# A four-block gated network on eight cores: repeated waits left out, waits in another order, no wait carriers, and a new order of all stages

## The edit

Each engine remembers the highest count that it has waited for on each semaphore, and leaves out a wait that this covers. In many stages the waits stand in another order, and the wait for one-off loads is moved behind or ahead of the others. The empty carriers on VectorE are gone, with their semaphore. `ORDER` is replaced from end to end; the set of stages, their instructions and `WARM` stay as they were. The diff, cut: the same replacement of `wait_ge` by `if new(...): wait_ge` is made in some 30 more places.

```diff
@@ ORDER: the whole list is replaced; the stretch of A1 and F1, before
-c.w2a A1.rstd:1 A1.pT:0 w2b A1.norm:1 A1.cpT:0 A1.scale:0 A1.xT:1 A1.out:0 A1.cxT:1 w2c A1.res:0 A1.s:1 c.w2c
-F1.stats:0 A1.max:1 F1.stats:0 A1.exp:1 F1.stats:0 d.simn F1.rstd:0 d.simn A1.pT:1 A1.scale:1 w3sim A1.cpT:1 F1.norm:0
-A1.out:1 A1.scale:1 k3 F1.norm:0 A1.res:1 c.k3 F1.norm:0 c.w3sim F1.stats:1 g.k3q0 F1.stats:1 F1.stats:1 F1.norm:0
-F1.rstd:1 f3q0 F1.norm:0 F1.norm:0 g.k3q1 d.t1 F1.xT:0 w2b c.f3q0 F1.norm:1 F1.cxT:0 g.k3q2 F1.gu0:0 F1.norm:1
-F1.norm:1 F1.gu1:0 g.k3q3 F1.norm:1 F1.tanh:0 F1.norm:1 f3q2 g.k2q2 F1.silu:0 w3a c.f3q2 w3a g.units F1.norm:1
-F1.silu:0 F1.xT:1 F1.gu0:1 F1.cxT:1 c.w3a F1.silu:0 g.k2q3 f3q1 c.w2b F1.silu:0 w3c F1.tanh:1 F1.silu:0 F1.silu:0
-c.f3q1 F1.silu:1 c.w3c F1.gu1:1 F1.silu:0 F1.silu:1 F1.hT:0 F1.chT:0 d.t2 F1.silu:1 F1.out:0 w3b F1.res:0 F1.silu:1
...
@@ ORDER: the same stretch, after
+F0.r2:1 F0.o0:1 F0.r1:1 g.k2q1 F0.r2:1 F0.o0:1 d.t1 A1.s:0 g.k2q2 F0.o1:1 F0.r3:1 F0.o1:1 A1.max:0 g.k2q3 F0.r3:1
+F0.o2:1 A1.exp:0 F0.scale:1 F0.o2:1 d.simn d.simn A1.scale:0 F0.scale:1 F0.o3:1 F0.o3:1 w2a F0.res:1 A1.stats:1 w2a
+A1.scale:0 A1.stats:1 A1.stats:1 d.simn c.w2a A1.rstd:1 A1.norm:1 A1.pT:0 d.simn A1.xT:1 A1.cpT:0 d.t2 A1.cxT:1 w2c
+A1.s:1 A1.out:0 c.w2c w3sim A1.max:1 A1.res:0 A1.exp:1 F1.stats:0 A1.pT:1 A1.scale:1 w2b F1.stats:0 A1.scale:1
+A1.cpT:1 F1.stats:0 d.biases c.w3sim F1.rstd:0 k3 A1.out:1 c.k3 F1.norm:0 A1.res:1 g.k3q0 F1.norm:0 F1.stats:1
+F1.norm:0 g.k3q1 F1.stats:1 f3q0 F1.norm:0 F1.stats:1 F1.norm:0 F1.rstd:1 F1.norm:0 c.f3q0 F1.xT:0 f3q1 g.k3q2
+F1.norm:1 F1.cxT:0 F1.gu0:0 g.k3q3 c.f3q1 F1.norm:1 w2b F1.tanh:0 F1.norm:1 F1.norm:1 F1.gu1:0 F1.norm:1 w3a F1.silu:0
+w3a F1.norm:1 F1.silu:0 F1.xT:1 F1.gu0:1 F1.cxT:1 c.w3a F1.silu:0 c.w2b w3c F1.silu:0 F1.tanh:1 F1.silu:0 F1.gu1:1
+F1.silu:0 c.w3c F1.silu:1 F1.silu:0 F1.silu:1 F1.hT:0 f3q2 F1.chT:0 F1.silu:1 c.f3q2 F1.out:0 w3b F1.res:0 F1.silu:1
...
+VECTOR_LAST = {(k, t): max(ORDER.index((f"{k}.n{q}", t)) for q in NORMED_BY_VECTOR)
+               > max(ORDER.index((f"{k}.n{q}", t)) for q in NORMED_BY_POOL) for k in SUBTRACTED for t in range(TILES)}
...
-        s_carry = sem("wait_carrier")
         block = stack.enter_context(nc.Block())
 
         def helpers(eng):
 
+            seen = {}
+
+            def new(semaphore, count):
+
+                if seen.get(semaphore.name, 0) >= count:
+                    return False
+                seen[semaphore.name] = count
+                return True
 
             def full(stage, t=None):
                 bank = banks[FILLS[stage]]
-                eng.wait_ge(bank.full, bank.order[stage, t])
+                if new(bank.full, bank.order[stage, t]):
+                    eng.wait_ge(bank.full, bank.order[stage, t])
                 return bank
 
             def free(stage, t=None):
                 bank = banks[FILLS[stage]]
-                if bank.order[stage, t] > 1:
+                if new(bank.drained, bank.order[stage, t] - 1):
                     eng.wait_ge(bank.drained, bank.order[stage, t] - 1)
                 return bank
 
             def drained(stage, t=None):
                 bank = banks[FILLS[stage]]
-                eng.wait_ge(bank.drained, bank.order[stage, t])
+                if new(bank.drained, bank.order[stage, t]):
+                    eng.wait_ge(bank.drained, bank.order[stage, t])
 
             def wait(name, n=0):
-                eng.wait_ge(events[name], n + 1)
-
-            return full, free, drained, wait
+                if new(events[name], n + 1):
+                    eng.wait_ge(events[name], n + 1)
+
+            return full, free, drained, wait, new
...
                 bank = banks[FILLS[stage]]
                 if k == "A0":
+                    drained("A0.xT", t)
                     drained(f"a{q}")
-                    drained("A0.xT", t)
+                    free(stage, t)
                     wait("mask_ready")
-                    pe.wait_ge(s_ones, 2)
-                    free(stage, t)
+                    if new(s_ones, 2):
+                        pe.wait_ge(s_ones, 2)
                     mm(bank.tile[:, 0:SB], xT[:, t, :], A0[:, q * SB:(q + 1) * SB], stop=False)
                     last = mm(bank.tile[:, 0:SB], ones_b[:, 0:P], mask_rows[:, :, :].rearrange("p h c -> p (h c)"),
                               start=False)
                 elif k == "A2":
-                    wait("spread_k2", SPREAD[f"g.k2q{q}", None])
                     drained("A2.q", t)
                     free(stage, t)
+                    wait("spread_k2", SPREAD[f"g.k2q{q}", None])
                     last = mm(bank.tile[:, 0:SB], qT[:, t, :],
                               spread["k2"][:, q * HB:(q + 1) * HB, :].rearrange("p h c -> p (h c)"))
                 else:
-                    drained(f"f3q{q}")
                     drained("A3.xT", t)
                     free(stage, t)
+                    drained(f"f3q{q}")
                     last = mm(bank.tile[:, 0:SB], xT[:, t, :], A3[:, q * SB:(q + 1) * SB])
                 filled(last, bank)
 
             def turn_probs(k, group, t):
 
                 hi = CUTS[GROUPS[group][1] - 1][1]
-                for q in range((hi - 1) // SB + 1):
-                    if q in NORMED_BY_POOL:
-                        wait(f"normed_{k}_pool", NORMED_POOL[f"{k}.n{q}", t])
-                    else:
-                        wait("normed_" + k, NORMED_VECTOR[f"{k}.n{q}", t])
+                needed = range((hi - 1) // SB + 1)
+                by_pool = [NORMED_POOL[f"{k}.n{q}", t] for q in needed if q in NORMED_BY_POOL]
+                by_vector = [NORMED_VECTOR[f"{k}.n{q}", t] for q in needed if q in NORMED_BY_VECTOR]
+                if by_vector and VECTOR_LAST[k, t]:
+                    wait("normed_" + k, max(by_vector))
+                wait(f"normed_{k}_pool", max(by_pool))
+                if by_vector:
+                    wait("normed_" + k, max(by_vector))
                 turn(f"{k}.p{group}", t, pr[:, t, :], group)
...
             def attend(k, group, t):
 
+                bank = banks[FILLS[k + ".out"]]
+                B = B0 if k == "A0" else B23[k]
+                drained(f"{k}.p{group}", t)
                 if group == "a" and k != "A0":
                     free(k + ".out", t)
-                bank = banks[FILLS[k + ".out"]]
-                B = B0 if k == "A0" else B23[k]
                 drained(("bT" if k == "A0" else "w" + k[1]) + group)
-                drained(f"{k}.p{group}", t)
...
             def f2_combT(t):
 
-                pe.wait_ge(s_ident_b, 1)
-                pe.wait_ge(s_padding, 6)
                 wait("comb_ready", t)
                 bank = free("F2.combT", t)
+                if new(s_ident_b, 1):
+                    pe.wait_ge(s_ident_b, 1)
+                if new(s_padding, 5):
+                    pe.wait_ge(s_padding, 5)
                 filled(pe.transpose(bank.tile[:, 0:P // 2].bitcast(BF16),
                                     comb[:, t, :, :].rearrange("p n e -> p (n e)"), ident_b[:, :]), bank)
 
...
             def after(step):
 
-                dve.wait_ge(s_dve, step)
-
-            def carry():
-
-                dve.sem_inc(s_carry, 1)
+                if new(s_dve, step):
+                    dve.wait_ge(s_dve, step)
 
             def taken_out(ins, bank):
...
                 n = link(dve.bn_stats(stat[:, t, :], x[:, t, :]))
                 yield
                 after(n)
-                carry()
                 n = link(dve.bn_aggr(mv[:, t, :], stat[:, t, :]))
                 yield
                 after(n)
...
             def add_scaled(k, t):
 
+                bank = full(k + ".out", t)
                 after(scale_done[k, t])
-                add_out(k, sc[:, t, 3:4], t)
+                taken_out(residual(t, bank.tile[:, 0:D], sc[:, t, 3:4]), bank)
...
             def take_best(values, n, t):
 
-                carry()
                 step = link(dve.max(out=best[:, t, :], in_=values))
                 yield
                 after(step)
                 step = link(dve.tensor_copy(taken[n][:, t, 0:n], best[:, t, 0:n]))
                 yield
                 after(step)
-                carry()
                 step = link(dve.match_replace(out=left[:, t, 0:values.free_size()], in_to_replace=taken[n][:, t, :],
                                               in_values=values, imm_value=TAKEN))
                 yield
@@ -1487,7 +1534,8 @@
...
```

More of the change, by code:

```diff
@@ L90 @@
[L90 to L104, removed]
@@ L115 @@
[L115 to L129, removed]
@@ L130 @@
[L130 to L139, removed]
+cT d.cstats d.cstats d.cstats g.ctx d.ctx A0.stats:0 A0.stats:0 A0.stats:1 k0 A0.stats:0 A0.stats:1 c.cT A0.rstd:0
@@ new lines @@
+A0.cb:0 A0.s2:1 c.bTa bTb A0.m2:1 A0.gate:1 A0.m3:1 c.bTb A0.gate:1 d.wsum A0.out:0 A0.tanh:1 A0.i1:1 d.wsum A0.out:0
+A0.n1:1 A0.e2:1 A0.up:1 A0.silu:1 g.ident A0.e3:1 A0.oa:0 g.units d.wsum bTc A0.up:1 A0.i0:1 c.bTc A0.i3:1 A0.n0:1
```

(113 more changed lines are left out.)

56 lines of the change are left out of this document (34 added, 22 removed).

## The program it belongs to

```python
for i in range(4):                      # layer i: attention A_i, feed-forward F_i
    x = x + tanh(g_xattn[i]) * A_i(layernorm(x), context)
    x = x + tanh(g_ffn[i]) * F_i(layernorm(x))
# A0: 16 heads of 64, masked context, with a parallel SwiGLU part; A1: one head, no weights
# A2, A3: 16 heads of 8, with projections
# F0: top-1 of 8 experts, 128 -> 256 -> 128; F1: ternary weights, 8-bit activations, 512 inner
# F2: grouped top-4 of 16 experts of 64, and shared ones of 128; F3: a dense layer and a picked low-rank one
```

## The kernel as it stood

| | us |
|---|---|
| median of 3 runs | 132.09 |
| the profiled execution, its own time | 132.24 |
| its span on the slowest core (core 3) | 130.5 |
| spans of the eight cores | 127.6 to 130.5 |
| TensorE busy, slowest core | 113.2 (87%) |
| VectorE busy | 88.1 (68%) |
| ScalarE busy | 61.9 (47%) |
| GpSimd busy | 36.9 (28%) |
| mean granted TensorE clock, core 3 | 0.974 |
| mean granted TensorE clock, core 6 (127.6 us) | 1.000 |

### Its profile

The page is one execution under the profiler, slowest core; times in us unless marked ns, Lnnn a source line. Parts: engine busy times, 40 slices in busy tenths (PEclk is TensorE's granted clock), DMA queues, the critical chain, the costliest instruction groups (busy, mean ns, idle before and its releaser), DMA issues.

```text
span 130.5 us, 2667 instructions; the slowest of 8 cores (127.6 to 130.5 us)
## 1 busy us (share of the span) xinstructions
PE 113.2 (87%) x839; PEld 96.1 (74%) x839; DVE 88.1 (68%) x347; ACT 61.9 (47%) x238; POOL 36.9 (28%) x66
## 2 busy tenths in 40 slices
PE   6769999999999999767987789889989897879771
...
DVE  1441875894655457589859589945999969982641
...
PEclk9999999999999999995599999999999999999999
...
DMA packets 2389, 8.14 MB, mean 62 GB/s; under 512 B 507, under 2 KB 1224, under 8 KB 1992
## 3 DMA queue, kind: packets, MB, share of 16 engines
...
## 4 chain that ended last, share of the span: by engine, by line
PE 55%; DVE 21%; ACT 8%; DMA 5%; issue 5%; POOL 3%; SPq 1%; DVEq 0%; ACTq 0%
PE psum_S L405 21%; PE psum_O L405 19%; PE psum_T L405 6%; DMA pack_wq<-in_w_wq 5%; PE psum_T L413 5%; DVE mx L1356 4%; DVE pr L1363 2%; ACT pr L941 2%; PE psum_X L405 2%; DVE rs L1371 1%; DVE x L1331 1%; PE psum_X L528 1%; DVE pr L1383 1%; ACT B L900 1%; POOL pr L1105 1%
## 5 line engine op out<-in xcount | busy, mean ns | idle before, releaser
L1087 POOL TENSOR_TENSOR rstd<-ve,half 128x1 f32<-128x1 f32 x16 | 9.2, 573 | 48.0 <-DVE ve L1297 48.0
L1105 POOL TENSOR_TENSOR pr<-pr,ri 128x308 f32<-128x308 f32 x18 | 12.9, 721 | 25.1 <-DVE ri L1376 25.1
L405 PE MATMUL psum_O<-B,pT 128*128 128x128 f32 (+1 forms) x120 | 15.9, 277 | 0.8 <-ACT pT L949 0.8
L941 ACT ACTIVATE pr<-psum_S,mx 128x77 f32<-128x77 f32 x48 | 15.1, 339 | 2.4 <-DVE mx L1356 2.4
L405 PE MATMUL psum_S<-xT,pack_top 128*128 128x128 f32 x120 | 15.6, 278 | 0.0
L405 PEld LDWEIGHTS psum_O<-B,pT 128*128 128x128 f32 (+1 forms) x120 | 14.6, 192 | 1.0 <-issue 1.0
L1356 DVE TENSOR_REDUCE mx<-psum_S 128x4 f32<-128x308 f32 x24 | 10.7, 469 | 5.7 <-PE psum_S L405 5.6
L405 PEld LDWEIGHTS psum_S<-xT,pack_top 128*128 128x128 f32 x120 | 14.3, 192 | 0.2 <-issue 0.2
L949 ACT ACTIVATE pT<-psum_T 128x512 f32<-128x512 f32 (+1 forms) x18 | 9.3, 528 | 5.4 <-PE psum_T L413 5.4
L405 PE MATMUL psum_S<-A,xT 128*128 128x308 f32 x32 | 10.3, 432 | 0.6 <-ACT xT L925 0.6
L413 PE MATMUL psum_T<-pack_base,pr 128*128 128x128 f32 (+1 forms) x60 | 9.2, 276 | 1.6 <-POOL pr L1105 1.0
...
## 6 DMA issues: line engine op xcount, KB each, us to landing
...
pack_att<-in_w_att SPq DMA_DIRECT2D x1, 521.5 KB, 17.3
...
```

The source lines that it names most:

```text
L405: return pe.matmul(out, stationary, moving, start=start, stop=stop, skip_group_check=True)
L941: last = act.activation(p[:, h, :], bank.tile[:, h * CTX:(h + 1) * CTX], Exp, bias=mx[:, t, head], accum_out=rs[:, t, head])
L1087: inc(pool.tensor_tensor(rstd[:, t:t + 1], ve[:, t:t + 1], half[:, :], ALU.pow), "rstd_ready")
L1105: inc(pool.tensor_tensor(p, p, inv, ALU.mult), f"normed_{k}_pool")
```

## A guess before measuring

The prediction took matmul work to set the pace between 33 and 50 us, with gains possible at joints and in the low-clock stretch. Terms of 0.6, 0.3 and 0.8 us made 1.7 off 132.09: 130.4 us, between 128.4 and 132.6.

## Measured

New time over old: 0.9737, so faster.

The kernel takes 128.81 us (median, 128.43 to 128.96, 4 runs) against 132.56 us of the kernel before (131.95 to 133.04, 4 runs): ratio 0.9737, 95% interval 0.9699 to 0.9775. The profiled execution took 128.96 us. A ratio is an estimate over all the rest and need not be the exact quotient of the medians.

What follows compares the result with a forecast made beforehand.

Steps and rivals of the forecast that it cites:

- three terms: Gains forecast over the whole kernel: wait carriers 0.6 us, waits left out or reordered 0.3 us, new order 0.8 us.
- the middle: 33 to 50 us on the slowest core: the matmul engine is busy for all 17.00 us, so reordering brings nothing.
- the joints: Where blocks meet, matmul engine partly idle, 2.22 us between 50 and 59 us: there the change can act.
- The carriers: Three joints through bn_stats and four carriers in F2's routing, about 0.12 us each: 0.84 us, counted as 0.6.
- The other waits: Waits left out or put in another order, along the chain: 0.3 us taken of some 6.5 us of "issue".
- The new order: Behind 58 us: k2 spread earlier, k3 folded later, chain partly relieved, shorter stretch at low clock; 0.8 us gained.
- two things that were to leave the chain: Behind 58 us: a spread of keys by GpSimd (0.71 us) and the ternary rounding (0.34 us), off the chain in part.
- A shorter time at the low clock: 59 to 66 us, at a granted clock of 0.53: this stretch was to shorten, within the 0.8 us of the order.
- the slower rival: Matmuls drawn from a joint, clock falls again, costing up to 3 us: 134.2 us; slower by over 1% had 0.18.

## Looking back

### Why the kernel came out faster, and what the prediction missed

The main cause of the gain is the cheaper waits, with the order of the stages second. The waits changed in three ways: the carriers (empty VectorE instructions that took a wait) went, a wait that an earlier one of the same engine covers was left out, and the wait that is met last was emitted first. Time is counted from the first to the last residual add, on cores whose clock stayed at 1.00 between them: 97.39 us before, 94.45 with the full change. With the old list of stages and all the new waits it is 95.55 us; with the new list and the old waits, 96.65. So the waits have 1.84 of the 2.94 us by themselves, the order 0.74, and 0.36 needs both.

- The direction was right, and 128.81 us lies in the range of 128.4 to 132.6, near its lower end: 3.75 us were won where 1.7 had been forecast. That the time fell inside is owed to the width of the range; two of the three terms were too small.
- That TensorE's throughput bounds the middle, where a new order brings nothing, and that the gain would arise at the joints: right in that nothing was won in the middle. But the new order lost there. Between 33 and 50 us TensorE is busy for 15.84 us where it had been busy for all 17.00, and by the end of A1 (the third block) the new list alone is 1.41 us behind. One VectorE step of 32x4 numbers, now beside a long row of GpSimd's spreading operations, takes 2.62 us in place of 0.28, and it is on the chain. The 1.08 us by which the last add of F0 is late fit this as the cause; it was not tested alone. The new list gets 1.09 us back in F1 and 1.10 in A2; the new waits gain in every part of the stretch.
- The carriers, 0.12 us each, 0.6 us in sum: the size of one was right (the gap behind bn_stats went from 0.15 to 0.03 us), the sum too small. Of the 22 carriers between the two adds it had counted seven. Taken out of the old kernel alone they gave 0.76 us; put back into the new one they cost 1.13, about nine carriers' worth, 0.44 of it on the way from A2 to the first add of F2, where the routing stands that had been discounted as partly hidden behind matmuls. This suggests that more of them lie on the chain in the new kernel.
- The other waits, 0.3 us: this is the term that failed. With carriers out, leaving repeats out and putting late waits first gave 1.08 us with the old list (96.63 to 95.55) and 1.56 with the new one (96.01 to 94.45). The 0.3 us had been a guess from the 6.5 us of "issue" in the chain, and that was not time spent on waits. The largest such piece ahead of A2's scores, 0.50 us, was for the most part ScalarE's copy of the queries (0.37 us), which the chain after shows by name, and the step takes 0.45 us still. The chain's row and the copy in the timeline, core 6 before:

```profile
71.85 0.50 issue
71.89 0.37 ACT L1007 ACTIVATE qT<-psum_X,sq 128x128 f32<-128x128 f32 x1 [0.64 <-PE psum_X L405]
```

- The two wait measures stand in for one another in the new list: with the carriers out and neither measure it is 96.01 us, with repeats left out alone 94.66, with late waits first alone 94.66, with both 94.45. That fits one mechanism, that a wait already met costs only when the engine comes to it after the late one: leaving repeats out takes most such waits away, and with the late wait first the rest are passed while the engine stands still. The mechanism is argued, not shown. Shown are the four times, and a handover to the matmuls at the end of F1 that is 0.10 us with the old wait order and 0.05 with the new one, whether repeats are there or not. The old list fits it less well: late waits first gave 0.63 us, and leaving repeats out gave 0.45 more on top, where the mechanism leaves them little to cost. And 0.40 of the 1.56 us is one gap of VectorE that only the kernel with neither measure shows, in which it waited for nothing that the profile names; its cause stays open.
- The new order, 0.8 us: the size was about right (0.74 with the old waits, 1.10 with the new), but as the rest of two gains of over 1 us and a loss of 1.41 that had not been foreseen, so the match is in part luck. Of the two things that were to leave the chain, the ternary rounding did: 1.18 us of it lay between the adds of A1 and F1 on a core at full clock, and none does with the new list. The spread of keys by GpSimd stayed in the chain of the slowest core (0.71 us at 58.93), and in that of the core at full clock it had not been before either. What had not been named is the gain in A2, where the order of the quarters moves the chain from VectorE to ScalarE: 9.69 us with the new list alone in place of 10.33.
- A shorter time at the low clock was part of that term and did not come. Between 59 and 66 us the slowest core had 0.53 before and 0.62 after, but its clock now falls sooner, and the slowest core's distance from one at full clock is 1.84 us (96.29 against 94.45) where it was 1.67 (99.06 against 97.39). Nor did a second fall come between the two adds, on which the slower rival hung.
- Outside the stretch, the slowest core's first add came 0.67 us sooner (28.39 against 29.06). With the new list alone the first adds lay between 27.43 and 30.27 on the eight cores, so this can't be put down to a part of the change.
